# The first head's loads between the projection's stores, and the search for the selected tokens in two halves before written-out experts

### Which function is being tuned?

```python
def reference(x, Wq, Wk, Wv, Wo, bo, w, v, gate_w, ln_w, ln_b, fc1s, b1s, fc2s, b2s, c, wmod):
    # x (2, 2048, 256), 16 heads of 16, 8 experts of width 1024, k = 4096 // 8 = 512 tokens each
    mod = (silu(c) @ wmod).reshape(2, 6, 1, 256)
    sa, ca, ga, sb, cb, gb = (mod[:, i] for i in range(6))   # ga, gb: magnitude at least 0.25, sign kept
    h = layernorm(x) * (1 + ca) + sa
    q, k, val = (split_heads(h @ W) for W in (Wq, Wk, Wv))
    R_hat = (1 + exp(v)) / (1 + exp(v - w * abs(i - j)))      # one row of factors of the distance per head
    scores = where(j > i, -inf, relu(q @ k.T) * R_hat)
    attn = softmax(scores / sqrt(16))
    x = x + ga * (merge_heads(attn @ val) @ Wo + bo)
    xf = (layernorm(x) * (1 + cb) + sb).reshape(4096, 256)
    scores = softmax(xf @ gate_w.T)
    vals, idx = top_k(scores.T, 512)                          # each expert picks 512 tokens
    for e in range(8):
        y = layernorm(xf[idx[e]]) * ln_w + ln_b
        o = gelu(y @ fc1s[e].T + b1s[e]) @ fc2s[e].T + b2s[e]
        out[idx[e]] += o * vals[e][:, None]                   # out starts as xf
    return x + gb * out
```

### What does the change do?

In the projection `load_head` is cut into seven parts. For the first head the wait for the first half's stores stands before unit 20 instead of 24, and one part is issued behind the store of each of the units 20 to 26, the factors first. In the mixture the one-hot columns, the finding matmuls and the spread are done for experts 0 to 3 and then for 4 to 7, in PSUM banks 5, 7 and 6; nine of the gate pairs stand between the second half's finding matmuls; the first expert's gathers have a semaphore each, and its transposes go chunk by chunk; the second spread stands behind these transposes. The loop over experts is written out on every engine but GpSimd, where it already was.

```diff
@@ -168,18 +168,27 @@
                 dst = bass.AP(tensor=dst.tensor, offset=dst.offset, ap=[dst.ap[0], [(short - long) * P, 2], dst.ap[1]])
                 eng.dma_start(dst, sums[VW * q:VW * q + HD + 1, j % 2, :, :]).then_inc(dumped[j % 2], 16)
 
-        def load_head(sp, h, b):
+        HEAD_LOADS = 7
+
+        def load_part(sp, h, b, m):
             t0 = b * N
-            for first, s, copies in ((0, 0, 3), (3, 1, 3), (6, 2, 2)):
+            if m == 0:
+                src = factor_rows[bass.ds(h, 1), 0:N]
+                src = bass.AP(tensor=src.tensor, offset=src.offset, ap=[[1, P], [1, N]])
+                sp.dma_start(factors[:, b, :], src).then_inc(loaded[b], 16)
+            elif m <= 3:
+                first, s, copies = ((0, 0, 3), (3, 1, 3), (6, 2, 2))[m - 1]
                 src = q_split[s, bass.ds(h * HD, HD), t0:t0 + N]
                 src = bass.AP(tensor=src.tensor, offset=src.offset, ap=[[0, copies], *src.ap])
                 sp.dma_start(stacks[first * HD:(first + copies) * HD, b, 0, :], src).then_inc(loaded[b], 16)
-            for first, count in ((0, 3), (3, 3), (6, 2)):
+            else:
+                first, count = ((0, 3), (3, 3), (6, 2))[m - 4]
                 src = k_split[0:count, bass.ds(h * HD, HD), t0:t0 + N]
                 sp.dma_start(stacks[first * HD:(first + count) * HD, b, 1, :], src).then_inc(loaded[b], 16)
 
-            src = factor_rows[bass.ds(h, 1), 0:N]
-            sp.dma_start(factors[:, b, :], bass.AP(tensor=src.tensor, offset=src.offset, ap=[[1, P], [1, N]])).then_inc(loaded[b], 16)
+        def load_head(sp, h, b):
+            for m in (*range(1, HEAD_LOADS), 0):
+                load_part(sp, h, b, m)
 
 
         with ExitStack() as st, nc.Block() as block:
@@ -243,16 +252,19 @@
                         sp.wait_ge(dist_done, 1)
                         for c in range(4):
                             sp.dma_start(factor_rows[:, c * DQ:(c + 1) * DQ], dist[32 * c:32 * c + H, :]).then_inc(st_dist, 16)
-                    if u == 4 * (NG // B) + 2 * SPLITS:
+                    if u == 4 * (NG // B) + SPLITS:
 
                         for i in range(SPLITS):
                             sp.wait_ge(st_split[i], 16 * 4 * (NG // B) // SPLITS)
                         sp.wait_ge(st_dist, 64)
-                        load_head(sp, 0, 0)
                     sp.wait_ge(part3, u + 1)
                     dst = (q_split, k_split)[which]
                     sp.dma_start(dst[:, m * P:(m + 1) * P, g * GW:(g + 1) * GW].rearrange("s p t -> p s t"),
                                  parts[u % SPLITS]).then_inc(st_split[u % SPLITS], 16)
+
+                    part = u - 4 * (NG // B) - SPLITS
+                    if 0 <= part < HEAD_LOADS:
+                        load_part(sp, 0, 0, part)
                 for i in range(SPLITS):
                     sp.wait_ge(st_split[i], 16 * 4 * NG // SPLITS)
 
...
-        def over_experts(eng, emit):
-
-            with eng.Fori(0, E // 2 - 1) as n:
-                emit(2 * n, n, 0, True, True)
-                emit(2 * n + 1, n, 1, True, True)
-            emit(E - 2, E // 2 - 1, 0, True, False)
-            emit(E - 1, E // 2 - 1, 1, False, False)
+        def gathered_all(eng, e):
+            if e == 0:
+                for c in range(EC):
+                    eng.wait_ge(gathered_first[c], 16)
+            else:
+                eng.wait_ge(gathered[e % 2], 16 * EC * ((e + 1) // 2))
 
...
-            with sp.Fori(0, E // 2 - 1) as i:
-                for j in range(2):
-
-                    sp.wait_ge(sum_done, i * (2 * EC) + (2 + (j + 1) * EC))
-                    load(2 * i + (2 + j), j)
-                    load_bias2(2 * i + (2 + j), j)
+            for e in range(2, E):
+                sp.wait_ge(sum_done, EC * (e - 1) + 2)
+                load(e, e % 2)
+                load_bias2(e, e % 2)
...
-            pe.wait_ge(onehot_done, 3)
-            for a in range(E // QE):
-                for t in range(NT):
-                    c = t * (E // QE) + a
-                    last = nc.tensor.matmul(found_ps[:, a, :], low_hot[:, :, :, c].rearrange("p q r -> p (q r)"),
-                                            token_of[:, :, :, :, c].rearrange("p s r q -> p q (s r)"), start=(t == 0), stop=(t == NT - 1))
-                last.then_inc(tokens_mm, 1)
-            pe.wait_ge(tokens_done, 1)
+            def find(a, t):
+                c = a * NT + t
+                last = nc.tensor.matmul(found_ps[a].rearrange("p q s r -> p (q s r)"), low_hot[:, :, :, c].rearrange("p q r -> p (q r)"),
+                                        token_of[:, :, :, :, c].rearrange("p s r q -> p q (s r)"), start=(t == 0), stop=(t == NT - 1))
+                if t == NT - 1:
+                    last.then_inc(tokens_mm, 1)
+
+            def spread_indices(a):
+                pe.wait_ge(tokens_done, a + 1)
+                for q in range(QE):
+                    last = nc.tensor.matmul(spread_ps[:, a, q, :], spread_ident[:, q, :, :].rearrange("p j l -> p (j l)"),
+                                            idx_f[:, a, q, :], start=True, stop=True)
+                last.then_inc(idx_spread, 1)
+
+            pe.wait_ge(onehot_done[0], 3)
+            for t in range(NT):
+                find(0, t)
+            pe.wait_ge(onehot_done[1], 3)
+            for t in range(4):
+                find(1, t)
             pe.wait_ge(scaled_ident, B * KC + QE)
-            for q in range(QE):
-                last = nc.tensor.matmul(spread_ps[:, q, :, :], spread_ident[:, q, :, :].rearrange("p j l -> p (j l)"),
-                                        idx_f[:, :, q, :], start=True, stop=True)
-            last.then_inc(idx_spread, 1)
-            for p in range(PB, PAIRS):
+            spread_indices(0)
+
+            pair = PB
+            for t in range(4, NT):
+                find(1, t)
+                if t % 3 == 0 and pair < PAIRS:
+                    gate_pair(pair)
+                    pair += 1
+            for p in range(pair, PAIRS):
                 gate_pair(p)
 
-            def turn(n, i):
-                pe.wait_ge(gathered[i], n * (16 * EC) + 16 * EC)
+            def turn_first():
+                for c in range(EC):
+                    pe.wait_ge(gathered_first[c], 16)
+                    for k in range(KC):
+                        last = nc.tensor.transpose(y_ps[k][:, c * P:(c + 1) * P], y_sb[:, 0, c, k * P:(k + 1) * P], ident[:, :])
+                        if c == EC - 1:
+                            last.then_inc(y_turned, 1)
+
+            def turn(e):
+                gathered_all(pe, e)
                 for k in range(KC):
                     for c in range(EC):
-                        last = nc.tensor.transpose(y_ps[k][:, c * P:(c + 1) * P], y_sb[:, i, c, k * P:(k + 1) * P], ident[:, :])
+                        last = nc.tensor.transpose(y_ps[k][:, c * P:(c + 1) * P], y_sb[:, e % 2, c, k * P:(k + 1) * P], ident[:, :])
                     last.then_inc(y_turned, 1)
 
-            def emit(e, n, i, ahead, gathers):
-                pe.wait_ge(ld_weights[i], n * 32 + 32)
+            def expert(e):
+                i = e % 2
+                pe.wait_ge(ld_weights[i], 32 * (e // 2 + 1))
                 pe.wait_ge(yt_done, e * KC + KC)
                 for f in range(FC):
                     pe.wait_ge(gelu_done, e * FC + (f + 1))
@@ -1246,8 +1285,8 @@
                         last = nc.tensor.matmul(fc1_ps[f % 2][:, :], w1_sb[i][:, k, f * P:(f + 1) * P], yt[:, i, k, :],
                                                 start=(k == 0), stop=(k == KC - 1))
                     last.then_inc(fc1_mm, 1)
-                if ahead:
-                    turn(n + i, 1 - i)
+                if e + 1 < E:
+                    turn(e + 1)
                 for c in range(EC):
                     pe.wait_ge(sum_done, e * EC + (c + 1))
                     for f in range(FC):
@@ -1258,14 +1297,16 @@
                     last.then_inc(fc2_mm, 1)
 
             pe.wait_ge(base_done, PAIRS)
-            turn(0, 0)
-            over_experts(pe, emit)
+            turn_first()
+            spread_indices(1)
+            for e in range(E):
+                expert(e)
...
-            act.wait_ge(high_done, 1)
-            nc.scalar.activation(token_of[:, 1, :, :, :].rearrange("p r q c -> p (r q c)"), high_hot.rearrange("p r q c -> p (r q c)"), ACT.Identity, scale=row_f[:, :]).then_inc(onehot_done, 1)
+            for a in range(QA):
+                act.wait_ge(high_done, a + 1)
+                nc.scalar.activation(token_of[:, 1, :, :, own(a)], high_hot[:, :, :, own(a)], ACT.Identity,
+                                     scale=row_f[:, :]).then_inc(onehot_done[a], 1)
...
-            over_experts(act, emit)
+            for e in range(E):
+                expert(e)
...
+            for a in range(QA):
+                for r in range(HIGH):
```

(87 more changed lines are left out.)

### Where does the old version spend its time?

One profiled execution on the slowest core, in us unless ns is written; L12 is line 12 of the kernel. 1 busy time (PEld: TensorE's weight loads), 2 busy tenths in 40 slices (PEclk: granted clock), 3 DMA queues, 4 the chain that ended last, 5 costly groups with the idle time before them and its releaser, 6 DMA issues. The chain is left out here.

```text
span 1561.4 us, 43682 instructions
## 1 busy us (share of the span) xinstructions
PE 1457.0 (93%) x16142; PEld 1139.9 (73%) x16142; DVE 1195.1 (77%) x3650; ACT 1063.5 (68%) x2293; POOL 928.1 (59%) x1542
## 2 busy tenths in 40 slices
PE   6994999999999999999999999999997648999997
PEld 4551788888888888888888888888876536666675
DVE  6643999999999999999999999999966694223222
ACT  3443788888888888988888888888874760211211
POOL 3332788778877877788777787788783002334322
PEclk9996899999999999999999999999998856999999
DMA  6334222322232223222232223222335324334431
GB/s 221 122 113 151 72 66 64 95 73 66 64 93 73 67 63 90 76 68 87 70 95 71 64 69 93 72 65 66 122 128 156 94 88 136 98 85 111 142 75 23
DMA packets 90031, 142.44 MB, mean 91 GB/s; under 512 B 18032, under 2 KB 69632, under 8 KB 85728
## 3 DMA queue, kind: packets, MB, share of 16 engines
q1 hardware_dynamic: 82058, 128.70, 26.6%
q0 software_dynamic: 6464, 9.29, 3.2%
q10 hardware_dynamic: 1302, 1.74, 0.3%
HBM read 109.56 MB, written 30.15 MB: 89 GB/s over the span
## 5 line engine op out<-in xcount | busy, mean ns | idle before, releaser
L804 PE MATMUL score_ps<-region_s 128*128 128x512 bf16 (+3 forms) x1280 | 405.3, 353 | 8.9 <-DVE maxima L883 4.6
L815 PE MATMUL turn_ps<-ident,region_a 128*128 128x128 f32 x2048 | 328.7, 274 | 2.8
L815 PE MATMUL turn_ps<-ident,region_x 128*128 128x128 f32 x2048 | 330.1, 274 | 0.0
L918 POOL TENSOR_SCALAR region_x<-region_x,maxima 128x1664 f32<-128x1664 f32 (+3 forms) x128 | 202.2, 1580 | 176.9 <-ACT region_x L855 173.5
L815 PEld LDWEIGHTS turn_ps<-ident,region_a 128*128 128x128 f32 x2048 | 255.2, 141 | 41.6 <-ACT region_c L850 10.1
L883 DVE CUSTOM_DVE_ANT_0 region_x<-score_ps,region_t,maxima 128x512 f32<-128x512 f32 (+1 forms) x416 | 268.9, 698 | 16.1 <-PE score_ps L804 16.1
L815 PEld LDWEIGHTS turn_ps<-ident,region_x 128*128 128x128 f32 x2048 | 253.0, 141 | 27.8 <-ACT region_o L850 6.5
L850 ACT ACTIVATE region_p<-turn_ps 128x512 f32<-128x512 f32 x384 | 223.9, 608 | 68.3 <-PE turn_ps L815 68.0
L850 ACT ACTIVATE region_o<-turn_ps 128x512 f32<-128x512 f32 x448 | 265.9, 616 | 0.2
L855 ACT ACTIVATE region_x<-region_x 128x384 f32<-128x384 f32 (+1 forms) x512 | 247.1, 507 | 3.9 <-DVE maxima L883 3.4
L883 DVE CUSTOM_DVE_ANT_0 region_a<-score_ps,region_t,maxima 128x512 f32<-128x512 f32 (+1 forms) x352 | 230.5, 693 | 17.3 <-PE score_ps L804 17.3
(11 more groups left out here) (218 smaller groups left out, 2420.1 us busy)
## 6 DMA issues: line engine op xcount, KB each, us to landing
region_t<-factor_rows SPq DMA_DIRECT2D x32, 1024.0 KB
region_x<-in_fc_t SPq DMA_DIRECT2D x16, 1024.0 KB, 8.5
region_s<-q_split SPq DMA_DIRECT2D x64, 192.0 KB
region_s<-k_split SPq DMA_DIRECT2D x64, 192.0 KB
q_split<-region_o SPq DMA_DIRECT2D x16, 384.0 KB, 2.7
k_split<-region_t SPq DMA_DIRECT2D x16, 384.0 KB, 2.6
heads_out<-region_o SPq DMA_DIRECT2D x254, 17.0 KB
region_x<-in_x SPq DMA_DIRECT2D x4, 1024.0 KB, 15.3
```

The source lines that it names most:

```text
L804: nc.tensor.matmul(score_ps[:, j % SB, 0:(hi - lo) * P], stacks[:, b, 0, t * P:(t + 1) * P], stacks[:, b, 1, lo * P:hi * P], start=True, s ...
L815: last = nc.tensor.transpose(turn_ps[:, (h * NR + j) % TB, q * P:(q + 1) * P], rows[t][:, k * P:(k + 1) * P], ident[:, :])
L918: nc.gpsimd.tensor_scalar(row, row, maxima[:, 4, n:n + 1], 1.0, ALU.add, ALU.mult).then_inc(shifted_pool, 1)
```

### How long did it take before?

| what | value |
|---|---|
| median of 3 runs | 1559.85 us (1557.88 to 1561.18) |
| the profiled execution's own time, and its span | 1563.45 us, 1561.4 us |
| TensorE matmul, busy | 1457.0 us (93%) |
| VectorE, ScalarE, GpSimd busy | 1195.1 (77%), 1063.5 (68%), 928.1 us (59%) |
| TensorE's granted clock, 40 slices of the span | 9996899999999999999999999999998856999999 |
| timeline: L525 from 114.45 us on | 12 matmuls in 5.31 us |
| timeline: wait of L1227 for VectorE's indices; the last four additions of L1478 | 0.71 us; 2.66 us |
| chain of waits, one expert: L1246, L1237, L1256 | 13.73, 0.87, 13.82 us on TensorE, back to back |

### Faster or slower?

New time over old: 0.9916, so faster.

The changed kernel takes 1547.05 us (median of 4 runs, 1545.46 to 1549.03) against 1559.91 us (4 runs) before: a ratio of 0.9916 with a 95% interval of 0.9899 to 0.9932, or 13.1 us less (10.6 to 15.8). The profiled execution took 1547.5 us with a span of 1545.6 us.

The account below looks back on a forecast made before the run. It took late stores holding ScalarE and idling TensorE to bound the projection's end, and TensorE to bound each expert. 12 us from the projection plus 4.5 from the search made 16.5, giving 1543.5 us, range 1535 to 1552.

Parts of the forecast that it names:

- each transfer has more time, I keep 5 us of waiting: Projection's end: factor load four stores earlier, one small load behind each store; about 12 of 14.8 idle plus 1.8 us removed.
- the first finds start some 2.5 us sooner: Search: with halved one-hot columns the first 32 matmuls start near 1285 us instead of 1287.45.
- VectorE's small instructions cost little less on half the columns: Search, one-hot building: instructions now at 141 and 136 ns each were expected to cost little less when halved.
- the gate pairs between the finds end a backlog of four additions: Search's end: 11 gate pairs of 12.42 us spread between the remaining finds avoid a backlog of 2.6 us.
- 2.5, 0.7 and 2.6 less 0.6 and 1: Search: earlier finds, index steps partly under matmuls, no backlog; against them later first transposed half, second spread; counted 4.5 us.
- written-out programs move nothing: Expert loop: each expert is bound by TensorE, 28.4 us without a gap, so writing the programs out gains nothing.
- The strongest way to end slower: Factor load blocks stores at 99 us, second 18 us wait; written-out programs starve at experts' start; about 1566 us; slower 0.03.

### Why was the prediction right within its range and wrong in two of its terms?

**The outcome.** Faster was forecast, by 16.5 us (12 from the projection, 4.5 from the search) to 1543.5, range 1535 to 1552. The kernel took 1547.05 us, 13.1 us less by the ratio (10.6 to 15.8).

**The main cause.** The projection's part brings most of it: alone it took 9.4 us less (6.6 to 12.2), the search's part alone 4.5 us less (2.7 to 6.4). What the projection's part brings is that the six small loads of the first head no longer stand together ahead of one store. Before, the seven loads of the first head went out together ahead of a store, this store landed after 18.6 us, and ScalarE waited 18.0 us for its buffer. About half of this wait, 9.2 us by a run with reshaped loads, comes from the shape of six of the loads, which keeps them on two or three of the sixteen DMA engines. In the middle of that stop the view of one stretch of the kernel before (columns: stretch, length, busy time of each engine, clock, share of the 16 DMA engines, GB/s) reads:

```profile
core 0: us, PE busy (x) PEld busy (x) DVE busy (x) ACT busy (x) POOL busy (x), PEclk, DMA share, GB/s
124.50:132.50 8.00, 0.00 (x0) 0.00 (x0) 0.00 (x0) 0.00 (x0) 0.00 (x0) 0.50 0.17 66
```

No engine computes, and the DMA engines are 17% busy at 66 GB/s. Two stretches of the changed kernel, in which small loads of three copies or splits ran between two stores:

```profile
112.20:113.20 1.00, 1.00 (x7) 0.87 (x6) 0.00 (x0) 0.00 (x0) 0.53 (x1) 1.00 0.21 76
116.00:117.00 1.00, 1.00 (x4) 0.52 (x3) 0.00 (x0) 0.00 (x0) 0.18 (x1) 1.00 0.20 77
```

A load of three copies is 192 KB; the share of 0.20 to 0.21 is about three of sixteen engines (0.19), at 76 to 77 GB/s, so 25 GB/s and 2.6 us for 64 KB on each of three engines. Further on, after the last of these loads, one of two splits, was issued at 116.62 us, the share between two stores is 0.13 at 48 to 51 GB/s (122.2 to 124.0 us), which is two engines (0.125) at the same 25 GB/s. Four loads of three and two of two put up to 384 KB on the fullest engine if it is the same one each time, an estimate of 15 us from these rows, and every store has a share of its own behind them there.

It is the same few engines: in the kernel before, between 111.6 and 114.0 us, three of these loads had been issued and the other three were being issued, the last by 113.4 us. Together they moved 56 GB/s, with this share of the 16 engines (packets, MB, share):

```profile
q1 hardware_dynamic: 33, 0.14, 17.6%
```

Two such loads on engines of their own would already have kept five or six of sixteen busy. And the queue as a whole does not stand behind them: once the factor load and the stores were issued too, the share rose to 92% over 115 to 120 us, before it fell back to the 17% above.

With each of the six loads issued as two or three loads of 16 rows, in the same place and of the same bytes, the slowest store landed in 8.1 us instead of 18.6, the wait fell from 18.0 to 8.8 us and the kernel took 11.4 us less (8.6 to 14.0). With the 1 MB factor load alone moved ahead the wait fell by 4.3 us. The change reaches its 9.4 us another way: it leaves the shapes as they are and puts one small load, not six, between two stores.

The Trainium skill states this rule in "DMA: Bandwidth & Descriptors", section "Why a DMA increments its semaphore by 16 and not by 1": a transfer runs on the largest number of engines, at most 16, that divides the slowest dimension of both its sides, and on the lowest-numbered ones. For a source that begins with three copies, or three splits, this makes three, and for two it makes two; for 16 rows it makes sixteen. The shares of 0.20 to 0.21 and 0.13 agree with three and two, and the 17.6% of three to six loads in flight agrees with the same engines each time; which of the sixteen they are no run here shows. The page's "Rules for kernel authors" warns of just such a zero-stride broadcast as outermost dimension.

**The step "each transfer has more time, I keep 5 us of waiting".** The direction was right and the size wrong. The prediction took the 1 MB factor load for the blocker and put the six small loads at nothing. The factor load is spread: moved ahead alone it took 4.3 us off the wait of 18.0, and 13.7 stayed. In the changed kernel each unit has a store's share (384 KB / 16 = 24 KB) and one small load's 64 KB on the fullest engines, 88 KB at 25 GB/s, an estimate of 3.5 us; ScalarE's casts came 3.46 to 3.52 us apart. That made six waits and 13.6 us on ScalarE instead of 5. Not all of them are lost, as TensorE ran ahead of them and ended the projection at 124.1 us, but it then stood for 10.83 us, where it stood for 3.72 before: 7.1 us of new idle. The prediction's 14.8 us of idle and 1.8 us of slow matmuls less 5 gave 12; less 7.1 they give 9.5, and the projection's part alone measured 9.4. With the loads of 16 rows in the changed kernel's places the waits for stores were 0.8 us, TensorE stood for 3.82 us, the attention, which the change had brought forward by 10.4 us, started another 5.6 us sooner, and the ratio to the kernel before was 0.9871 (0.9836 to 0.9906).

**The step "the first finds start some 2.5 us sooner".** Right: 2.65 us (8.75 us after the turning of the places instead of 11.40). Its premise, that VectorE's small instructions cost little less on half the columns, was too pessimistic: they took 108 and 102 ns instead of 141 and 136, which is 1.6 of the 2.65 us.

**The step "the gate pairs between the finds end a backlog of four additions" (2.6 us).** Wrong as far as the traces go. The backlog, and with it a TensorE wait of 4.0 us and a first expert's layer of 16.69 us with the clock at 0.85 on average over 1324 to 1341 us, was seen in the one profiled execution of the kernel before. Three other kernels with the same search show a wait of 0.78 us and 14.0 us for the layer. The changed kernel with the gate pairs put back behind the finds has the same wait of 0.78 us, and took 12.3 us less than the kernel before (9.7 to 14.8), against 13.1: no difference beyond the intervals. The search's part alone still measured the 4.5 us that were forecast (2.7 to 6.4). That is partly luck: the terms named for it (2.5, 0.7 and 2.6 less 0.6 and 1) add to 4.2 and contain this one, while the traces without the backlog show 2.5 to 3.5 us for the whole stage. What delayed VectorE's additions in that execution, and how often it happens, stays open; I did not try to bring it about.

**The step "written-out programs move nothing".** It holds as far as was measured. An expert takes 28.4 us of TensorE in both traces (1339.27 to 1367.69 us after), and the two parts without the written-out programs, 9.4 and 4.5 us, add to more than the whole change's 13.1. With intervals of 2 to 3 us an effect of that size is not excluded, as the written-out programs were not timed by themselves.

**The strongest way to end slower,** a second wait of 18 us behind the factor load, did not come. A store issued at 101.30 us, 3 us behind that load, landed after 9.0 us and held ScalarE for 2.58 us, up to 110.39 us; no wait was longer.

### What carries over to other kernels?

When a wait for a DMA lasts long while the DMA engines are 10 to 20% busy, look at the shape of what was issued ahead of it, not at its bytes: an outermost dimension of two or three keeps the transfer on two or three engines, and everything queued later that needs those engines waits for them. Spreading such loads in time hides part of it (9.4 us here, 6.6 to 12.2), and so does reshaping them where they stand (11.4 us, 8.6 to 14.0); both together left 0.8 us of the waits for stores. And before a stage is costed from one trace, look at the same code in another one: here some 5.5 us of one stage were missing in three others.

### What did the hardware show beyond what I expected?

- Loads of 192 KB with three copies or splits outermost held 0.20 to 0.21 of the DMA engines at 76 to 77 GB/s. In the changed kernel's first 4 us behind the factor load (98.3 to 102.3 us), whose outermost dimension is 128 rows, the share was 0.91 at 227 GB/s, stores and small loads of that stretch included.
- More and smaller loads cost SyncE time: 16 issues took 7.5 us ahead of the factor load, where six took 4.5 us.
- VectorE's comparisons of half the columns took 102 ns each (32 in 3.27 us) against 136 for all of them (32 in 4.34 us). Both halves of the one-hot columns together took 12.4 us (1271.13 to 1283.54), where the single pass took 8.9, so building in halves is the longer work for VectorE. It pays here because the second half is built under the first half's 32 matmuls.
